# Mixture stage: sorted token numbers from matrix products, rows and shares gathered per tile, up-weights split by GpSimd one stage earlier

**Trace summary.** One profiled execution on the slowest core, in us unless ns is written; L12 is line 12 of the kernel. 1 busy time (PEld: TensorE's weight loads), 2 busy tenths in 40 slices (PEclk: granted clock), 3 DMA queues, 4 the chain that ended last, 5 costly groups with the idle time before them and its releaser, 6 DMA issues.

```text
span 1854.8 us, 38325 instructions
## 1 busy us (share of the span) xinstructions
PE 1418.7 (76%) x12649; PEld 1024.7 (55%) x12649; DVE 1132.2 (61%) x3047; ACT 748.3 (40%) x1510; POOL 682.5 (37%) x790
## 2 busy tenths in 40 slices
PE   5999489984349938997069559988997206999997
PEld 2666146654336615666069335654666205888886
DVE  4777467754425527786136467776877863566664
ACT  2665145542025515662057223334663003444443
POOL 3332255524745534532534115653342051111111
PEclk9999689995579969997589788997997557999999
DMA  2039800000122322140131310000000013000000
GB/s 105 19 90 304 247 1 2 2 7 21 56 63 79 82 50 52 36 192 23 38 82 32 86 52 1 1 12 17 15 8 11 1 51 89 9 7 9 10 10 8
DMA packets 83612, 91.71 MB, mean 49 GB/s; under 512 B 7730, under 2 KB 69819, under 8 KB 82400
## 3 DMA queue, kind: packets, MB, share of 16 engines
q1 hardware_dynamic: 71808, 66.83, 12.5%
q0 software_dynamic: 11616, 22.44, 4.5%
HBM read 46.02 MB, written 44.46 MB: 49 GB/s over the span
## 4 chain that ended last, share of the span: by engine, by line
PE 50%; DVE 18%; POOL 9%; DVEq 8%; issue 7%; ACT 3%; DMA 3%; POOLq 1%; SPq 0%; ACTq 0%
PE psum L232 4%; PE psum L1001 4%; PE psum L2078 4%; PE psum L220 3%; DVE psum L465 3%; PE psum L208 3%; DVEq L464 3%; PE psum L2035 3%; PE psum L2036 3%; PE psum L2034 3%; POOL region_dram L1295 2%; PE psum L264 2%; PE psum L1444 2%; PE psum L2061 2%; POOL mixed_dram L2431 2%
## 5 line engine op out<-in xcount | busy, mean ns | idle before, releaser
L599 POOL TENSOR_SCALAR work<-work,const,zero 128x512 f32<-128x512 f32 x240 | 186.8, 811 | 0.0
L390 ACT ACTIVATE work<-psum 128x1024 f32<-128x1024 f32 x128 | 131.1, 1024 | 135.9 <-DVE psum L465 135.2
L463 DVE TENSOR_REDUCE top<-psum 128x16 f32<-128x1024 f32 x128 | 156.0, 1219 | 45.5 <-PE psum L208 45.3
L383 ACT ACTIVATE work<-psum 128x512 f32<-128x512 f32 x256 | 138.9, 595 | 84.3 <-PE psum L220 84.0
L465 DVE TENSOR_TENSOR psum<-psum,top 128x1024 f32<-128x1024 f32 x128 | 157.8, 1233 | 9.8 <-issue 0.4
L669 POOL TENSOR_TENSOR rstd<-veps,minus_half 128x4 f32<-128x4 f32 x53 | 53.7, 1014 | 272.7 <-DVE veps L662 272.0
L232 PEld LDWEIGHTS psum<-Vblk,work 128*64 128x64 f32 x4096 | 130.3, 138 | 41.0 <-issue 22.8
L220 PEld LDWEIGHTS psum<-const,work 128*128 128x128 f32 x1024 | 114.9, 142 | 66.3 <-issue 50.6
L232 PE MATMUL psum<-Vblk,work 128*64 128x64 f32 x4096 | 146.5, 225 | 5.7 <-DVE work L477 5.5
L208 PE MATMUL psum<-work 64*64 64x512 f32 x1024 | 145.7, 642 | 6.0 <-issue 2.8
L220 PE MATMUL psum<-const,work 128*128 128x128 f32 x1024 | 138.1, 279 | 0.0
(11 more groups left out here) (419 smaller groups left out, 3292.1 us busy)
## 6 DMA issues: line engine op xcount, KB each, us to landing
region_dram<-X SPq DMA_DIRECT2D x16, 1152.0 KB, 12.4
work<-ctx_t_dram SPq DMA_DIRECT2D x32, 256.0 KB, 3.1
work<-region_dram SPq DMA_DIRECT2D x71, 72.0 KB, 1.9
X<-parts_dram POOLq DMA_DIRECT2D x16, 256.0 KB, 5.3
arena_b<-f_w_dram SPq DMA_DIRECT2D x2, 2048.0 KB, 11.3
arena_a<-f_w_dram SPq DMA_DIRECT2D x2, 1984.0 KB, 20.7
arena_a<-f_w_dram SPq DMA_DIRECT2D x2, 1536.0 KB, 13.5
mixed_dram<-blank SPq DMA_DIRECT2D x3, 900.0 KB, 11.6
```

The source lines that it names most:

```text
L383: act.activation(k.PT[c % 2][:, half * GT:(half + 1) * GT], k.bank[4 + half][:, :], ACT.Copy).then_inc(s["PT"], 1)
L463: dve.tensor_reduce(top, sc, AX_X, ALU.max)
L599: last = pool.tensor_scalar(k.Kblk[gp][:, :, h, :], src, CONST(k.const, "head")[:, h:h + 1], k.zero[:, 0:1], ALU.mult, ALU.add)
```

**Starting point.**

| what | value |
|---|---|
| median of 3 runs | 1855.04 us (1854.16 to 1856.17) |
| the profiled execution, its own time | 1856.59 us |
| span of the profiled execution | 1854.8 us |
| busy share: PE, DVE, ACT, POOL | 76%, 61%, 40%, 37% |
| 1440 to 1496 us: PE busy, DVE busy | 10.50 us, 48.12 us |
| 1496 to 1545 us: PE busy, DVE busy, POOL busy | 0.45 us, 18.94 us, 31.67 us |
| 1600 to 1700 us (tile loop): PE, DVE, POOL busy | 100.00 us, 60.57 us, 12.14 us |
| granted TensorE clock in these three stretches | 0.50, 0.50, 1.00 |
| DVE tensor_tensor on 128x1024 f32 (L465), mean | 1233 ns |
| GpSimd tensor_scalar on 128x512 f32 (L599), mean | 811 ns |

**Reference program.**

```python
x = x + jnp.tanh(g_xattn[3]) * _L3_xattn_ref(_layernorm(x, axis=-1), ctx_1024, ctx_1024, ...)
x = x + jnp.tanh(g_ffn[3]) * _L3_ffn_ref(_layernorm(x, axis=-1), ...)

def _moe_forward(...):                                   # T=4096, E=32, 4 groups, 2 chosen, top 6
    scores = jax.nn.sigmoid(x @ gate_weight.T)
    sc = scores + gate_bias
    grp = sc.reshape(T, N_GROUP, E // N_GROUP)
    _, gidx = jax.lax.top_k(jax.lax.top_k(grp, 2)[0].sum(-1), TOPK_GROUP)
    ...
    _, topidx = jax.lax.top_k(masked, TOP_K)             # only experts of the two chosen groups
    tw = jnp.take_along_axis(scores, topidx, axis=-1)
    tw = tw / (tw.sum(-1, keepdims=True) + 1e-20) * ROUTED_SCALE
    ...                                                  # silu(gate) * up, down, for each expert
    routed = jnp.einsum('te,teh->th', cw, eo)
    shared = jax.nn.silu(x @ shared_w_gate) * (x @ shared_w_up) @ shared_w_down
    ...                                                  # anchor experts, chosen by topidx[:, 0]
    return routed + shared + ANCHOR_ALPHA * anchor
```

**Change tried.**

- The token rows go to DRAM in token order with one plain transfer, as soon as the statistics are there. The shares go to DRAM in a second plain transfer.
- The sorted order is computed as numbers: VectorE writes two sets of marks (which row, which tile a token belongs to), TensorE multiplies them in 32 matmuls, and the result is the token number of each sorted place.
- GpSimd then gathers, tile by tile, 128 token rows and 128 share rows by these numbers. The gathers of the first tiles stand ahead of the loop, the rest in it, one of each for a tile beside the scatter of the result.
- VectorE computes the places before the shares, and no longer splits the up-weights.
- GpSimd splits the up-weights during the attention stage ahead, 656 columns in each of eight groups, by multiplication and subtractions.
- The blank rows written to DRAM at the start are no longer needed.

```diff
@@ Attention.gpsimd
+        def split_up(g):
+            step = MIX_UP // GROUPS
+            if g == 0:
+                pool.wait_ge(k.loaded["f3"], 16 * k.loads["f3"])
+            for at in range(g * step, (g + 1) * step, GT):
+                end = min(at + GT, (g + 1) * step)
+                value, n = k.w3[:, at:end], end - at
+                high, low = (w[:, at:end] for w in k.w3_parts)
+                big, rest = k.split_u[:, 0:n], k.split_u[:, GT:GT + n]
+                pool.tensor_scalar(big, value, 4097.0, k.zero[:, 0:1], ALU.mult, ALU.add)
+                pool.drain()
+                pool.tensor_tensor(rest, big, value, ALU.subtract)
+                pool.drain()
+                pool.tensor_tensor(big, big, rest, ALU.subtract)
+                pool.drain()
+                pool.tensor_tensor(low, value, big, ALU.subtract)
+                pool.drain()
+                pool.tensor_copy(high, big)
+                pool.drain()
...
             if not last:
                 block_keys(g + 1, 1 - gp, range(HB))
                 layer_rstd(pool, k, g + 2, s, past, self.rope)
+            if self.kind == "x3":
+                split_up(g)
...
@@ Mixture.tensor
+        def numbers():
+            for t in range(TILES):
+                if t % 8 == 0:
+                    pe.wait_ge(s["m_places"], past["m_places"] + t // 8 + 1)
+                last = pe.matmul(k.bank[7][:, 0:MIX_TILES + 1], self.in_row(t // 8)[:, t % 8, :], self.in_tile()[:, t, :],
+                                 start=(t == 0), stop=(t == TILES - 1))
+            last.then_inc(s["m_numbers"], 1)
...
         places()
-        pe.wait_ge(k.loaded["f3"], 16 * k.loads["f3"])
-        pe.wait_ge(s["wsplit"], past["wsplit"] + 4)
+        numbers()
...
@@ Mixture.scalar
         def normalise(j):
-            if j % self.CHUNK == 0:
-                i = j // self.CHUNK
-                act.wait_ge(s[f"in{i}"], past[f"in{i}"] + 16)
+            self.fetched(act, j)
...
@@ Mixture.vector
             dve.drain()
+            dve.wait_ge(s["m_numbers"], past["m_numbers"] + 1)
+            dve.tensor_scalar(self.at("ids").bitcast(I32), k.bank[7][:, 0:MIX_TILES], self.NONE, None, ALU.add)\
+                .then_inc(s["m_ids"], 1)
             dve.tensor_reduce(self.at("best"), lead, AX_X, ALU.max)
...
             dve.tensor_tensor(w[:, :, :, 0:8], self.at("sc").rearrange("p (t q e) -> p t q e", t=TILES, q=G3),
-                              each(share, [P, TILES, G3, 8]), ALU.mult)
+                              each(share, [P, TILES, G3, 8]), ALU.mult).then_inc(s["m_w"], 1)
...
-            dve.tensor_copy(self.at("slot").bitcast(I32), self.at("best")).then_inc(s["slots"], 1)
+            slot, low = self.at("slot").bitcast(I32), self.at("most")
+            dve.tensor_copy(slot, self.at("best"))
+            dve.drain()
+            dve.tensor_scalar(slot, slot, P - 1, None, ALU.bitwise_and)
+            dve.drain()
+            dve.tensor_copy(low, slot)
+            dve.drain()
+            dve.tensor_tensor(self.at("best"), self.at("best"), low, ALU.subtract)
+            dve.tensor_scalar(self.at("veps"), self.table("token"), self.NONE, None, ALU.subtract)
+            dve.drain()
+            shape = [P, TILES, MIX_TILES + 1]
+            dve.tensor_tensor(self.in_tile(), self.at("best").unsqueeze(2).broadcast_to(shape),
+                              self.table("start")[:, 0:MIX_TILES + 1].unsqueeze(1).broadcast_to(shape), ALU.is_equal)
+            dve.drain()
+            dve.tensor_tensor(self.in_tile(), self.in_tile(), self.at("veps").unsqueeze(2).broadcast_to(shape), ALU.mult)
+            for q in range(4):
+                dve.tensor_tensor(self.in_row(q), low[:, q * 8:(q + 1) * 8].unsqueeze(2).broadcast_to([P, 8, P]),
+                                  self.table("number").unsqueeze(1).broadcast_to([P, 8, P]), ALU.is_equal)\
+                    .then_inc(s["m_places"], 1)
...
             u = 3 * j + n
             b = 2 * (u % 2)
             part = self.at(f"up3{u % 2}")
-            w_at = j * MIX_ROW + MIX_COLS.at["w"][0]
+            w_at = self.share_at + j % self.SHARES * MIX_W
+            if n == 0:
+                i = j % self.SHARES
+                dve.wait_ge(s[f"g_sent{i}"], past[f"g_sent{i}"] + 16 * (j // self.SHARES + 1))
...
         choose()
+        candidates()
         slots()
-        dve.wait_ge(k.loaded["f3"], 16 * k.loads["f3"])
-        for i in range(4):
-            split_weights(i)
+        shares()
...
@@ Mixture.gpsimd
-        for t in range(TILES):
-            pool.indirect_dma_start(k.mixed_dram, bass.IndirectOffsetOnAxis(slot[:, t:t + 1], 0), rows[:, t, :], None)\
-                .then_inc(s["m_sent"], 16)
+        def fetch(j):
+            pool.indirect_dma_start(self.at("rows")[:, self.sorted_at + j % self.READ * MIX_ROW:][:, 0:MIX_ROW], None, k.mixed_rows,
+                                    bass.IndirectOffsetOnAxis(self.ids(j), 0), bounds_check=B * S - 1, oob_is_err=False)\
+                .then_inc(s[self.FETCHED[j % len(self.FETCHED)]], 16)
+
+        def fetch_share(j):
+            pool.indirect_dma_start(self.share(j), None, k.share_rows, bass.IndirectOffsetOnAxis(self.ids(j), 0),
+                                    bounds_check=B * S - 1, oob_is_err=False).then_inc(s[f"g_sent{j % self.SHARES}"], 16)
+
+        pool.wait_ge(s["m_stored"], past["m_stored"] + 16)
+        pool.wait_ge(s["m_ids"], past["m_ids"] + 1)
+        for j in range(4):
+            fetch(j)
+        pool.wait_ge(s["m_wout"], past["m_wout"] + 16)
+        for j in range(3):
+            fetch_share(j)
         for j in range(MIX_TILES):
...
+            if j + 3 < MIX_TILES:
+                fetch_share(j + 3)
+            if j + 4 < MIX_TILES:
+                fetch(j + 4)
...
@@ Mixture.sync
-        sp.wait_ge(s["m_sent"], past["m_sent"] + 16 * TILES)
-        for i, (a, b) in enumerate(self.chunks()):
-            sp.dma_start(k.arena_b[:, a * MIX_ROW:b * MIX_ROW].rearrange("p (j d) -> p j d", d=MIX_ROW),
-                         k.mixed_dram[a * P:b * P, :].rearrange("(j p) d -> p j d", p=P)).then_inc(s[f"in{i}"], 16)
+        sp.wait_ge(s["m_rows"], past["m_rows"] + GROUPS)
+        sp.wait_ge(s["m_cols"], past["m_cols"] + 1)
+        sp.dma_start(k.mixed_dram, self.rows()).then_inc(s["m_stored"], 16)
+        sp.wait_ge(s["m_w"], past["m_w"] + 1)
+        sp.dma_start(k.share_dram, self.shares()).then_inc(s["m_wout"], 16)
```

More of the change, by code:

```diff
@@ L1357, in expert_constants @@
     SORT_W(c, "first32")[:] = E3 - np.arange(E3)[None]
+    SORT_W(c, "number")[:] = row[None]
     SORT_W(c, "token")[:] = row[:, None] * TILES + np.arange(TILES)[None]
@@ L1934 @@
 class Mixture:
-    CHUNK, RING = 10, 4
+    RING, SHARES, READ = 4, 3, 5
+    FETCHED = ("back4", "back5", "sent", "m_sent")
+    NONE = float(B * S)
     def __init__(self, k):
@@ L1948, in __init__, with fetched, in_tile, in_row @@
         n, u = MIX_TILES, 3 * MIX_TILES
+        self.shares_at = MIX_UP + TILES * (MIX_TILES + 1)
+        self.share_at = TILES * MIX_ROW
+        self.sorted_at = self.share_at + self.SHARES * MIX_W
         self.s, self.past = k.signals(
             {x: GROUPS for x in ("stats", "rstd", "xn", "lnT", "hT", "logits", "m_rows")}
-            | {"m_exp": 1, "m_chosen": 1, "counts": 1, "kept": 1, "places": 1, "slots": 1, "owner": 1, "m_sent": 16 * TILES,
-               "m_tables": 16, "wsplit": 4, "m_first": 1}
+            | {"m_exp": 1, "m_chosen": 1, "counts": 1, "kept": 1, "places": 1, "slots": 1, "owner": 1,
+               "m_tables": 16, "m_first": 1, "m_w": 1, "m_wout": 16, "m_cols": 1, "m_stored": 16, "m_places": 4, "m_numbers": 1,
+               "m_ids": 1}
+            | {x: 16 * len(range(i, n, len(self.FETCHED))) for i, x in enumerate(self.FETCHED)}
+            | {f"g_sent{i}": 16 * len(range(i, n, self.SHARES)) for i in range(self.SHARES)}
             | {x: n for x in ("m_xn", "m_x", "m_Y")} | {x: u for x in ("up", "silu", "hid", "pT", "hidT", "m_down")}
-            | {f"in{i}": 16 for i in range(len(self.chunks()))}
             | {f"back{i}": 16 * len(range(i, n, self.RING)) for i in range(self.RING)})
         self.gate = ATT_W(k.att_w, "gate3")
-    def chunks(self):
-        return [(a, min(a + self.CHUNK, MIX_TILES)) for a in range(0, MIX_TILES, self.CHUNK)]
+    def fetched(self, eng, j):
+        x = self.FETCHED[j % len(self.FETCHED)]
+        eng.wait_ge(self.s[x], self.past[x] + 16 * (j // len(self.FETCHED) + 1))
+    def in_tile(self):
+        return self.k.in_tile.rearrange("p (t j) -> p t j", t=TILES)
+    def in_row(self, q):
+        return self.k.in_row[:, q * 8 * P:(q + 1) * 8 * P].rearrange("p (t n) -> p t n", t=8)
+    def ids(self, j):
+        return self.at("ids").bitcast(I32)[:, j:j + 1]
     def at(self, name):
@@ L1970, in rows, with shares, share @@
     def rows(self):
-        return self.k.arena_b[:, 0:TILES * MIX_ROW].rearrange("p (t n) -> p t n", t=TILES)
```

(64 more changed lines are left out.)

**Outcome.** The edit saved 1.2% of the run time.

The kernel takes 1832.88 us (median of 4, 1831.08 to 1833.65) against 1855.01 us before: 22.1 us or 1.2% less, ratio 0.9879 with a 95% interval of 0.9862 to 0.9896. The profiled execution took 1831.08 us with a span of 1829.3 us, the shortest of the four, so the spans differ by 25.5 us and the medians by 22.1.

A forecast was written before the change was run, and what follows sets the result against it. The sorting chain alone was taken to set the tile loop's start, and TensorE to bound the loop. 1855 us less 34 gained, plus 3 for attention stage and clock, gave 1824 us, range 1816 to 1836.

The forecast's parts named there:

- The main cause of the gain: Before the tile loop: scatters and load back set its start; removing them moves the first weighing from 1548.8 to near 1515, 34 us.
- The rest of that path: VectorE ahead of the loop: reordered work plus six passes and small ones, some 9 us, shares ready near 1506.
- Storing the shares: Between shares and tile loop: writing 786 KB to DRAM, estimated at 5 us.
- the first gather of shares: Before the first weighing: issue and landing about 2.4 us, as for the last scatter.
- The split that was hidden: VectorE's weight split before the loop ran beside the scatters, so it was hidden.
- it just fits; I allow 2 us in all: Attention stage: GpSimd's split of about 7.3 us a group fits its 8.2 us wait for the keys; 2 us allowed.
- The rival of the forecast: Attention stage: split does not fit, blocked keys late, most of 58 us added, about 1870 us; chance of slower 0.04.
- The gathers were hidden in the loop: Tile loop: GpSimd has about three issues of 1.3 us in 8.1 us of a tile, hidden.
- The clock: At the loop's start: clock rises later while TensorE waits for shares, 1 us allowed.

**Why the prediction was right, and where its terms were off.**

The forecast was 1824 us, range 1816 to 1836, faster; the kernel took 1832.88 us. Direction and range held; the likeliest time was 8.9 us too low. The gain came where it was expected, and two costs were mis-sized or missing.

*The main cause of the gain.* The forecast said that 32 scatters and the load back behind them set the start of the tile loop and that the change takes them off this path. This was right and is shown. With 16 of the 32 scatters left out, the kernel before took 1832.39 us instead of 1855.56, and the way from the first scatter to the first weighing shrank by 20.5 us, 1.28 us a scatter. The change itself shortens the way from the group choice to the first weighing from 78.8 to 42.0 us, by 36.8 us; the forecast had 34. This is the main cause of the measured gain.

*The rest of that path.* The forecast gave VectorE 9 us of new work ahead of the loop, and this was right: the shares were ready 35.6 us behind the group choice (1478.5 to 1514.2), forecast 36 us (1470 to 1506). Storing the shares was an estimate of 5 us without a row behind it, and the first gather of shares was taken as 2.4 us, with gaps 9 us together. The two took 6.4 us: 4.0 us from the store's issue (1514.19) to the first share gather (1518.19), and 2.4 us from there to the first weighing.

*The split that was hidden.* The forecast took VectorE's split of the up-weights as hidden beside the scatters, so that moving it brings no gain by itself. This was right: with half of the scatters left out and the split unchanged the loop began 20.5 us earlier, so the split did not hold it back. Once the scatters are gone it does: with the gathers in place and the split back on VectorE, the kernel took 1839.66 us instead of 1832.88, with the loop's start 22.9 us behind the shares instead of 6.4.

*The step that failed: "it just fits; I allow 2 us in all" for the attention stage.* The split did fit, though more closely than was forecast: a group's split was taken as 7.3 us and took 9.0 from start to end (1321.18 to 1330.22), and the wait it had to fit in was taken as 8.2 us, an average, and is 9.2 us in the steady groups. GpSimd is idle for 1.22 us before the next group's blocked keys in the changed kernel, but 1.14 us of that are there only because the group got longer. And the stage took 8.5 us more. The forecast asked only whether GpSimd had the time and not which VectorE instructions would run at that moment. The four normalising instructions of a group, a `tensor_scalar` from SBUF to SBUF right behind GpSimd's scale computation, met the split's first instructions and took 2.26 us instead of 1.11, and each group took 1.14 us more, the last one 2.0 us. With the split in one piece (longer instructions, less work in all) they took 3.01 us, the group 1.90 us more, and the kernel 1838.52 us. With the split held back until they had ended they took 1.11 us again, and the kernel 1825.48 us. The Trainium skill, SBUF — State Buffer, section SBUF: two separate sides, says that a VectorE instruction in a mode that uses two ports and a GpSimd instruction exclude each other for the whole length of the one that began first. The trace agrees: one normalising instruction took 1.30 us, where one alone takes 0.34, and ended 0.1 us behind the GpSimd subtraction of 1.33 us beside it; the longest took 1.37 us. VectorE's passes over PSUM in the same stage kept their 1.22 and 1.23 us.

The rival of the forecast, keys that come late because the split does not fit, did not come true in this kernel. Only when the split was made to wait had GpSimd no idle time left before the keys, and a group took 19.11 us instead of 18.51.

*A term that was missing.* The end of the span came 11.7 us after the start of the last result scatter instead of 8.3. The time behind the end of that issue was 5.9 us with 53 indirect issues of GpSimd in the stage (half of the scatters left out), 7.3 us with the 69 of the kernel before, and 10.7 us with the 111 of the changed kernel. With a drain of GpSimd added in each tile of the changed kernel it was 1.8 us, and the kernel took 1825.03 us. The gathers were hidden in the loop, as forecast (297.1 us instead of 297.7 from first weighing to last scatter), and still cost 3.4 us here, because the stage's only drain behind them, at its end, takes longer the more issues stand before it. That it is the number of issues and not their bytes or kind was not separated.

*The clock.* The forecast allowed 1 us for a clock that rises later while TensorE waits for the shares. The way from the first weighing to the last scatter was 0.6 us shorter and not longer, so this was no cost: in the first 6 us from the first weighing the granted clock was 1.00, the full 2.4 GHz, against 0.80 before.

The terms add up: 36.8 us and 0.6 us gained, 8.5 us and 3.4 us lost, 25.5 us by the spans. The two profiled executions are not the medians of their kernels, whose difference is 22.1 us: the one before took 1856.59 us, 1.6 above its median, and the one after 1831.08 us, 1.8 below. Of the 8.9 us by which the likeliest time was too low, 6.5 lie in the attention stage, 3.4 at the end of the span and 3.4 in this remainder; 2.8 us of the path to the loop and 1.6 us of the clock and the loop went the other way. Without these 4.4 us the time would have been about 1837.3 us, outside the range, so that the range held partly by luck.

**What to carry to other kernels.**

When work moves to an engine with idle time, look not only at whether it fits but at which instructions of the other engines then run at the same moment: VectorE's `tensor_scalar` from SBUF to SBUF stood still behind GpSimd's here, its passes over PSUM did not, and a wait that holds the moved work back by some 3 us was worth more than the idle time it used up. When a long series is taken off a path, list what ran hidden beside it, since that becomes the path. Work that is hidden in a loop can still be paid at the stage's end: count GpSimd's indirect issues since its last drain, and try a drain where it has idle time (here 7.9 us of the whole kernel).

**What the runs showed of the hardware that was not expected.**

- A drain of GpSimd behind many indirect DMA issues is long: 5.9, 7.3 and 10.7 us from the end of the last issue to the end of the program with 53, 69 and 111 issues in the stage, and 1.8 us with a drain in each tile, where one issue stood before the last drain. The 37 drains in the loop cost 1.5 us in all, from the first result scatter to the last.
- Such a gap stands not only at the end of the program. Where the two earlier sorted stages of the kernel before end, GpSimd's last issue ends at 663.7 and 1027.0 us and the next stage's first transfers are issued at 673.5 and 1034.1 us, 9.8 and 7.2 us later. These stages have 135 and 71 indirect issues, so the gap does not grow in proportion to their number, and no run put a drain there to show what it consists of.
- Where the two engines met, GpSimd's instructions became longer too: in the changed kernel the subtraction of 512 columns beside the normalising took 1.33 us instead of 1.27, and the last one of 144 columns 0.82 instead of 0.49 us, beside a VectorE `tensor_tensor` (L517) from 1328.74 to 1329.43.
